# Another order of the edge preparation in a graph layer with a mixture of experts

**Profiler page.** One profiled execution on the slowest core, in us unless ns is written; L12 is line 12 of the kernel. 1 busy time (PEld: TensorE's weight loads), 2 busy tenths in 40 slices (PEclk: granted clock), 3 DMA queues, 4 the chain that ended last, 5 costly groups with the idle time before them and its releaser, 6 DMA issues.

```text
span 1555.3 us, 23883 instructions
## 1 busy us (share of the span) xinstructions
PE 1271.5 (82%) x8525; PEld 1018.0 (65%) x8525; DVE 1012.1 (65%) x2372; ACT 499.1 (32%) x1071; POOL 747.1 (48%) x658
## 2 busy tenths in 40 slices
PE   0126466899499999899999888883999999999995
PEld 0014344799489998788888777772567567657754
DVE  5786269999387777767676478885165457346436
ACT  0335352233133333333333255652312321221220
POOL 8243878788777787877777002234021122112112
PEclk9968679999799999999999987875999999999998
DMA  4636449322333323333332193222011230230200
GB/s 126 213 119 234 139 156 271 92 84 86 97 93 91 104 85 90 89 96 92 92 96 86 47 375 120 82 74 84 29 64 50 87 106 14 90 102 27 94 3 9
DMA packets 100152, 158.93 MB, mean 102 GB/s; under 512 B 19821, under 2 KB 77287, under 8 KB 99537
## 3 DMA queue, kind: packets, MB, share of 16 engines
q1 hardware_dynamic: 71492, 88.02, 16.9%
q0 software_dynamic: 27088, 68.62, 14.8%
q10 hardware_dynamic: 1472, 0.96, 0.3%
HBM read 106.26 MB, written 54.73 MB: 104 GB/s over the span
## 4 chain that ended last, share of the span: by engine, by line
PE 40%; POOL 31%; issue 10%; DVE 9%; SPq 4%; ACT 3%; DMA 3%; POOLq 0%; DVEq 0%; ACTq 0%
POOL gath L758 27%; PE pH L1018 14%; PE pR L1031 13%; DVE rows L1403 3%; PE pR L947 3%; SPq L541 2%; PE pT L810 2%; PE pR L829 2%; PE pG L969 2%; POOL gath L690 2%; PE pR L951 1%; PE pR L871 1%; PE pR L872 1%; DMA load_table<-starts 1%; PE pH L810 1%
## 5 line engine op out<-in xcount | busy, mean ns | idle before, releaser
L758 POOL DMA_INDIRECT gath<-xn_table,stage x422 | 498.2, 1181 | 131.5 <-issue 128.2
L871 PE MATMUL pR<-res,rows 128*128 128x257 f16 x1372 | 312.8, 273 | 0.7 <-DVE sums L1454 0.7
L872 PE MATMUL pR<-res,rows 128*128 128x256 f16 x1372 | 312.7, 272 | 0.0
L1403 DVE TENSOR_TENSOR rows<-key,rows 128x1568 f16<-128x1568 f16 (+1 forms) x275 | 265.9, 967 | 0.0
L796 POOL DMA_INDIRECT out_rows<-res,stage x64 | 71.5, 1117 | 394.9 <-DVE res L1655 343.3
L1403 DVE TENSOR_TENSOR rows<-lane,rows 128x1024 f16<-128x1024 f16 (+1 forms) x275 | 188.7, 686 | 8.1 <-PE pT L856 6.1
L1119 ACT ACTIVATE rows<-pH 128x392 f16<-128x392 f32 x223 | 101.1, 495 | 251.2 <-PE pH L856 251.1
L1119 ACT ACTIVATE rows<-pT 128x392 f16<-128x392 f32 x224 | 101.9, 497 | 181.7 <-PE pT L856 181.5
L871 PEld LDWEIGHTS pR<-res,rows 128*128 128x128 f16 x1372 | 133.2, 97 | 16.4 <-issue 1.1
L872 PEld LDWEIGHTS pR<-res,rows 128*128 128x128 f16 x1372 | 133.6, 97 | 13.7
L856 PE MATMUL pH<-rows 128*128 128x196 f16 x1125 | 124.1, 252 | 19.4 <-DVE rows L1403 19.0
(11 more groups left out here) (204 smaller groups left out, 1975.0 us busy)
## 6 DMA issues: line engine op xcount, KB each, us to landing
gath<-in_L_ffn_w SPq DMA_DIRECT2D x8, 1024.0 KB, 7.4
res<-in_L_ffn_w SPq DMA_DIRECT2D x8, 1024.0 KB, 7.4
slot_table<-fill SPq DMA_DIRECT2D x1, 7930.0 KB
stage<-slot_table SPq DMA_DIRECT2D x8, 910.0 KB
gath<-xn_table,stage POOLq DMA_INDIRECT x422, 3.0
code_table<-sums SPq DMA_DIRECT2D x8, 781.2 KB
rows<-in_x SPq DMA_DIRECT2D x6, 1024.0 KB, 9.7
xn_table<-res SPq DMA_DIRECT2D x6, 1024.0 KB
```

The costliest lines, as they stand in the source:

```text
L758: nc.gpsimd.indirect_dma_start(gath[:, (j % SLOTS) * COLS + k % COLS, 0:2 * D], None, xn_table, bass.IndirectOffsetOnAxis(ap=src_ix[:, k:k ...
L871: nc.tensor.matmul(pD[:, 0:CNT], of, pieces[:, h, D:D + CNT], start=first, stop=False)
L872: done = nc.tensor.matmul(pD[:, 0:D], of, pieces[:, h, 0:D], start=False, stop=last)
L1403: done = nc.vector.tensor_tensor(v.rearrange("p n (a b) -> p n a b", b=4), like[:, :].rearrange("p (a b) -> p a b", b=4).unsqueeze(1).to_b ...
```

**Old kernel.**

| what | value |
|---|---|
| median of 3 runs | 1557.72 us (1556.49 to 1563.22) |
| profiled execution, its span | 1557.08 us, 1555.3 us |
| mean granted TensorE clock | 0.926 |
| busy, share of span | PE 82%, DVE 65%, POOL 48%, ACT 32% |
| chain that ended last, by engine | PE 40%, POOL 31%, issue 10%, DVE 9%, SPq 4% |
| its largest line | POOL gath L758 27% |
| 0 to 200 us, busy (PE, DVE, ACT, POOL) | 62.56, 114.78, 66.19, 109.51 us |
| 320 to 400 us, busy (PE, DVE, ACT, POOL) | 80.00, 77.43, 27.20, 64.45 us |

**Reference program.**

```python
# N=6250 nodes, D=256; E=200000 edges sorted by dst; src random; dst dense at low node numbers
def layer(x, src, dst):                               # x: layernorm of the input
    msg_sum = segment_sum(x[src], dst, N)
    deg = segment_sum(ones(E), dst, N)
    agg = msg_sum / maximum(deg, 1)[:, None]
    f = gelu(agg @ W_l.T + b_l + x @ W_r.T)
    return layernorm(f) * gamma + beta + x
...
x = x + layer(_layernorm(x), src, dst)
x = x + experts(_layernorm(x))   # 8 experts, top 1, capacity 5N/(4*8), relu, 256 -> 1024 -> 256
```

**Change tried.**

- The first edges of rows of 200 edges are spread by products with a diagonal instead of a trip through DRAM; ScalarE takes signs against the thresholds with an accumulated sum, in place of VectorE's comparisons.
- Group starts are laid out so that a partition finds the start of the group whose chunks it reads. Tile 0's 32 groups are read directly by 32 small DMAs on SyncE. Constant rows on GpSimd are shorter.
- The bias b_l is added by a product with a row of ones on TensorE instead of on GpSimd.
- ScalarE's normalization of the next group is interleaved with the copies of the present one.
- The check that each group's edges fit its chunks still moves the starts through DRAM, in another place.
- Batches of one-hots no longer cross a change of the chunk count within a tile. The range table of the fallback is gone.

```diff
 # SyncE
-            load_x(0)
-            sp.wait_ge(room_set, 1)
-            sp.dma_start(room_table.rearrange("(a n) -> a n", a=1), room_row).then_inc(room_stored, 16)
...
+            for g in range(3):
+                load_x(g)
...
             sp.wait_ge(codes_made, 1)
-            for g in range(4, 6):
-                load_x(g)
...
             for k in range(SHIFTS):
                 at = (k * COPY_ROWS + 1) * P - k * ALIGN
                 sp.dma_start(code_table...[at:at + E]..., code_i.bitcast(I32)).then_inc(code_stored, 16)
-            sp.wait_ge(starts_found, 2)
-            sp.dma_start(start_table..., starts[:, 0, :]).then_inc(starts_stored, 16)
-            sp.dma_start(load_table..., starts[:, 1, :]).then_inc(loads_stored, 16)
-            sp.wait_ge(loads_stored, 16)
-            sp.dma_start(start_row, load_table[0:NCAP]...).then_inc(starts_ready, 16)
...
-            sp.wait_ge(chunk_row_made, len(RUNS) + 1)
-            sp.dma_start(chunk_table[2:3, :], chunk_row).then_inc(chunk_stored, 16)
-            sp.wait_ge(chunk_stored, 48)
-            sp.dma_start(chunk_in, chunk_table[2, :]...).then_inc(chunk_in_in, 16)
+            for g in range(3, 6):
+                load_x(g)
...
+            def load_first(q0):
+                sp.load(start, start_row[0:1, q0:q0 + 8])
+                for q in range(q0, q0 + 8):
+                    c = GROUP_CHUNKS[0][q]
+                    at = sp.snap(start[q - q0], min_val=P, max_val=P + E - P * c)
+                    sp.dma_start(first_codes[:, FIRST_COL[q]:FIRST_COL[q + 1]],
+                                 code_table...[bass.ds(at, P * c)].rearrange("(p c) -> p c", p=P)
+                                 ).then_inc(first_codes_in, 16)
...
+            def move_starts():
+                sp.wait_ge(starts_found, 1)
+                parts = [...]                       # four parts
+                for p, r, at, n in parts:
+                    sp.dma_start(start_table[at:at + n, :]..., starts[p, r, :]).then_inc(starts_stored, 16)
+                sp.wait_ge(starts_stored, 64)
+                sp.wait_ge(next_set, 1)
+                for p, r, at, n in parts:
...
+                    sp.dma_start(next_start[p, r, :], start_table[...]...).then_inc(next_start_in, 16)
...
                 sp.dma_start(rows_table[:, t0:t0 + nt, :], rows[:, t0:t0 + nt, 0:D]).then_inc(rows_spilled, 16)
+                if 1 <= g <= 4:
+                    if g == 1:
+                        sp.wait_ge(starts_ready, 1)
+                        sp.wait_ge(code_stored, 16 * SHIFTS)
+                    load_first(8 * (g - 1))
                 for b, h0 in enumerate(range(0, nt, HALF)):
                     n = min(HALF, nt - h0)
-                    sp.wait_ge(res_biased, t0 + h0 + n)
+                    sp.wait_ge(r_sb0, t0 + h0 + n + 2)
                     sp.dma_start(res_table[...], res_stage[:, b, 0:n, :]).then_inc(res_spilled[b], 16)
-                if g == 2:
-                    sp.wait_ge(starts_ready, 16)
+                if g == 4:
                     for u in range(3):
                         gather_ixs(u, 0)
             for u in range(3, NT - T):
                 gather_ixs(u, 1)
+            move_starts()
 # GpSimd, in the loop over groups
-                for b, h0 in enumerate(range(0, nt, HALF)):
-                    n = min(HALF, nt - h0)
-                    pool.wait_ge(r_sb0, t0 + h0 + n + 2)
-                    v = res_stage[:, b, 0:n, :]
-                    nc.gpsimd.tensor_tensor(v, v, b_l_sb..., ALU.add).then_inc(res_biased, n)
 # TensorE
+            for n in range(EN // ROW_EDGES):
+                b, at = n // HALF, n % HALF * EP
+                done = nc.tensor.matmul(pH[b][:, at:at + EP], ones[0:EP, :], spread[:, n, :], start=True, stop=True)
+            done.then_inc(firsts_ps, 1)
...
+                        nc.tensor.matmul(pR[c][:, 0:D], ones[0:1, :], b_l_sb[0:1, :], start=True, stop=False)
 # ScalarE
+            for r in range(ROUNDS):
+                for b in range(2):
+                    nc.scalar.activation(..., pH[b][:, 0:HALF * EP], ACT.Sign, bias=minus[:, r:r + 1], scale=1.0,
+                                         accum_out=signs[:, b, r:r + 1]).then_inc(signs_found, 1)
...
             for g, (t0, nt) in enumerate(GROUPS):
-                if g == 1:
-                    act.wait_ge(fill_ready, 1)
-                    spread_starts()
-                if g + 1 < len(GROUPS):
-                    normalize(g + 1)
+                more = GROUPS[g + 1][1] if g + 1 < len(GROUPS) else 0
+                if more:
+                    begin_norm(g + 1)
                 for j in range(nt + 1):
+                    if j < more:
+                        normalize(g + 1, j)
 # VectorE
-            dve.wait_ge(firsts_in, 16)
-            for r in range(ROUNDS):
-                own(nc.vector.tensor_scalar(below[:, 0:EDGE_ROWS], firsts_wide, thresholds[:, r:r + 1], None, ALU.is_lt))
-                own.wait()
-                own(nc.vector.tensor_reduce(row_found[:, 0, r:r + 1], below[:, 0:EDGE_ROWS], AX.X, ALU.add))
+            dve.wait_ge(signs_found, 2 * ROUNDS)
+            own(nc.vector.tensor_tensor(row_found[:, 0, :], signs[:, 0, :], signs[:, 1, :], ALU.add))
...
-            chunk_rows()
-            dve.wait_ge(next_start_in, 16)
+            dve.wait_ge(chunk_edges_in, 16 * PER)
+            dve.wait_ge(code_stored, 16 * SHIFTS)
+            chunk_rows(0, ROUND_CHUNKS[0], 0, 1)
+            chunk_rows(ROUND_CHUNKS[0], PER, 1, FULL + 1)
+            dve.wait_ge(by_row_made, 4)
+            first_rows()
+            dve.wait_ge(next_start_in, 64)
```

More of the change, by code:

```diff
@@ L88 @@
 GATHER_COLS = GATHER_COL[NT - T]
[L89 to L96, removed]
-TURN = 4
+NEXT = (T - 1) * TG
+FULL, REST = NEXT // P, NEXT % P
+assert REST + TG == P
+FIRST_ROUND, TILE_ROUND = FULL, FULL + 1
+ROUNDS = FULL + 2
+LATER = [c for tile in GROUP_CHUNKS[1:] for c in tile]
+ROUND_CHUNKS = [max(LATER[r * P:(r + 1) * P]) for r in range(FULL + 1)]
+ROUND_SLOT = [sum(ROUND_CHUNKS[:r]) for r in range(FULL + 2)]
+PER = ROUND_SLOT[FULL + 1]
+TURN = 4
+FIRST_COLS = TILE_CHUNKS[0]
+FIRST_COL = [sum(GROUP_CHUNKS[0][:q]) for q in range(TG + 1)]
+ROOMS = [P * c - (ALIGN - 1) for c in LATER + GROUP_CHUNKS[0]] + [P * c for c in GATHER_CHUNKS]
+ROOMS += [0] * (ROUNDS * P - len(ROOMS))
+ROOM_AT = [k for k in range(ROUNDS * P) if k == 0 or ROOMS[k] != ROOMS[k - 1]] + [ROUNDS * P]
+ROOM_RUNS = [(k, e - k, ROOMS[k]) for k, e in zip(ROOM_AT, ROOM_AT[1:])]
 PAIR_CHUNKS = [[sum(c[q * PAIR:(q + 1) * PAIR]) for q in range(PG)] for c in GROUP_CHUNKS]
@@ L117 @@
 EN = E // EP
-ROUNDS = -(-(NCAP + 1) // P)
 FB_COLS = 2
 FB_P = ROW_EDGES // FB_COLS
-assert EDGE_ROWS * ROW_EDGES == E == EP * EN and EN % ROW_EDGES == 0 and NCAP <= (P - 1) * ROUNDS
-BATCHES = [(t, c0, min(BATCH, TILE_CHUNKS[t] - c0)) for t in range(T) for c0 in range(0, TILE_CHUNKS[t], BATCH)]
+assert EDGE_ROWS * ROW_EDGES == E == EP * EN and EN % ROW_EDGES == 0
+PARTS = [(0, c0, min(PART, FIRST_COLS - c0), None, None) for c0 in range(0, FIRST_COLS, PART)]
+for t in range(1, T):
+    q, c0 = 0, 0
+    while q < TG:
+        c, m = GROUP_CHUNKS[t][q], q
+        while m < TG and GROUP_CHUNKS[t][m] == c and (m - q + 1) * c <= PART:
+            m += 1
+        PARTS.append((t, c0, (m - q) * c, q, m - q))
+        q, c0 = m, c0 + (m - q) * c
+BATCHES = [(t, c0 + k, min(BATCH, n - k)) for t, c0, n, _, _ in PARTS for k in range(0, n, BATCH)]
+PART_OF = [i for i, part in enumerate(PARTS) for _ in range(0, part[2], BATCH)]
 CHUNK_GROUP = [[q for q in range(TG) for _ in range(GROUP_CHUNKS[t][q])] for t in range(T)]
@@ L217, in leave @@
         self.n, self.off = self.start + self.per * trips, None
[L220 to L231, removed]
 def gnn_moe(nc, x, src, dst, w_l, b_l, w_r, gamma, beta, gate_w, gate_b, w1, b1, w2, b2, out):
@@ L288, in gnn_moe @@
         o += P * PER
+        first_lanes, first_keys = (stage_flat[:, o + k * FIRST_COLS // 2:o + (k + 1) * FIRST_COLS // 2].bitcast(F16)
+                                   for k in range(2))
+        assert FIRST_COLS % 2 == 0
+        o += FIRST_COLS
         src_ix = stage_flat[:, o:o + GATHER_COLS].bitcast(I32)
         o += GATHER_COLS
[L291 to L295, removed]
+        start_row = stage_flat[0:1, o:o + TG + NT - T].bitcast(I32)
+        o += TG + NT - T
+        slot_turn, chunk_turn = (stage_flat[:, o + k * PER:o + (k + 1) * PER] for k in range(2))
+        chunk_ix, chunk_shift, chunk_place = (stage_flat[:, o + k * PER:o + (k + 1) * PER].bitcast(I32) for k in range(2, 5))
+        o += 5 * PER
         assert o <= 2 * G * ROW, o
@@ L307, in gnn_moe @@
         thresholds = sb("thresholds", [P, ROUNDS])
-        row_found = sb("row_found", [P, 6, ROUNDS])
+        minus = sb("minus", [P, ROUNDS])
+        key_base = sb("key_base", [P, ROUNDS])
+        signs = sb("signs", [P, 2, ROUNDS])
+        row_found = sb("row_found", [P, 3, ROUNDS])
```

(187 more changed lines are left out.)

232 lines of the change are left out of this document (78 added, 154 removed).

**Estimate beforehand.** The prediction took the chain up to the first one-hot to set the end: it comes at about 206 us instead of 228, so 1557.7 - 22 - 2 = about 1534 us, 8 in 10 between 1512 and 1552.

**Effect.** Slower: a run takes 5.7% more time than it did.

The changed kernel takes 1650.41 us (1646.41 to 1655.52) against 1560.47 us for the kernel before, measured side by side: a ratio of 1.0572, 95% interval 1.0514 to 1.0629. It is slower by 90 us where a gain of 24 was forecast. The profiled execution took 1647.39 us, with a span of 1644.5 us. Executions judged disturbed are left out of the ratios and intervals here; only the kernel before with the one-row product has any, two of its four, and its profile is one of them.

A forecast was written before the change was run, and what follows sets the result against it.

The forecast's parts named there:

- the end moves with the first one-hot: Whole kernel: the change acts on the preparation alone, so the end moves by as much as the first one-hot, 228 to 206 us.
- a small product per tile fits into TensorE's idle time: Preparation: GpSimd's 29.4 us of bias adds go to TensorE as a small product per tile, done in idle time.
- the groups keep a pace of about 18 us, with one stall behind GpSimd's gathers: Normalization: groups at about 18 us and one stall behind 18 chunk gathers (21.4 us) end it at about 163 us.
- The strongest way to a slower time: SyncE's queue: code stores and small loads stretch groups to 24 us, first one-hot about 238, kernel 1567 us; slower 0.06.
- ScalarE's stall on the starts goes and group 1 begins at about 70 us: Preparation: signs on ScalarE and products replace both DRAM trips, so group 1 starts from about 70 us instead of about 112.
- list loads of 23 us and a trip of about 10 us stand ahead of the first one-hot: SyncE: 18 tiles' gather lists (23 us), then the starts' DRAM trip (about 10 us), put the first one-hot at 206 us.
- the 33 in my sum: From SyncE's last result store to the first one-hot: 23 us of list loads plus about 10 for the starts' trip.
- the 173 in my sum: SyncE's last result store, put at 173 us against 217.5, after normalization ends at about 163.
- A further 2 us in the sum: The last term of 1557.7 - 22 - 2; the prediction does not say where these 2 us come from.

The follow-up runs named there:

- the old order: The changed kernel, one-row product kept, but ScalarE normalizes the next group in one go ahead of the loop over tiles: 1625.68 us, ratio 1.0417.
- the two repairs: The changed kernel with the bias product made of 128 rows and the next group normalized ahead of the loop over tiles: 1561.62 us, ratio 1.0006.

**Why the prediction was wrong.**

**The measured outcome and its main cause.** The change made the kernel 90 us slower (1650.41 against 1560.47 us, ratio 1.0572) because the loop over the seven groups of tiles in the preparation got 87.9 us longer: from group 1's third tile to the last result store 180.2 us instead of 92.3. The earlier start of that tile (23.9 us) and the longer way from the last result store to the first one-hot (25.8 us) nearly cancel. Two things in the loop did it. The bias product of one row left TensorE at the lower clock (granted 0.50, 1.2 GHz) through stretches in which it worked without a pause, so a tile took 3.58 us instead of 1.1. About 1.7 us of a tile are the clock: at the higher level (2.4 GHz) one with the one-row product took 1.90 us, in the run with the old order. And ScalarE's interleaved normalization finishes the next group's pieces only after the present group's tiles, while SyncE waits for those pieces before it stores the present group's results, so ScalarE stood still at every boundary until the store landed (13.2 us idle at 138.63 us). With a 128-row product alone the kernel took 1620.07 us, with the old order alone 1625.68 us, with both 1561.62 us, which is the time of the kernel before (ratio 1.0006, 0.9983 to 1.0029).

**That the end moves with the first one-hot: right.** It came 89.8 us later, and the span grew by 89.2 us. Over all eight traces the span past the first one-hot varies between 1326 and 1338 us, so the rule holds to about 12 us, and the closer fit of these two is partly luck.

**That a small product per tile fits into TensorE's idle time: wrong, and one of the failing steps.** I put it at nothing in the sum and did not ask about the clock. The 98 instructions took 58.6 us, and the 196 beside them rose from 64.5 to 99.8 us. The same product with 128 rows has the same columns; the kernel with it took 30 us less, and a single run without the product only 5.5 us less again. The Trainium skill, page "TensorE: Matmul & The Clock Gate", Part 1, says that the throttled state is the default and that activity releases it. The trace agrees for the kernel before and for 128 rows (from 0.50 to 0.99 and to 0.95 within a group), but not for one row in the changed kernel: 18.95 busy us of 19 at 0.50.

**That the groups keep a pace of about 18 us, with one stall behind GpSimd's gathers: wrong, another failing step.** They took about 37.5 us, and no work of GpSimd stands in the chain between 100 and 330 us, so the one stall did not come. The sum has no term for the interleaving: I did not follow whom the later pieces keep waiting. SyncE's program has the next group's pieces ahead of the present results, and the new loads of the first tile stand between as well, 5.6 us for eight. The strongest way to a slower time that I named, result stores delayed by these loads to 24 us a group and 1567 us, names the right queue, but its size is too small and the clock is missing.

**That ScalarE's stall on the starts goes and group 1 begins at about 70 us: right, but another stall took its place.** Group 1's first product ran at 69.77 us. After two tiles ScalarE stood for 29.52 us until the first result stores landed, so the third tile came at 101.0 us against 124.9: 24 us won instead of the some 40 that I reckoned with (70 us against 112). The eight code stores (31.6 us) and the three input loads behind them (26.4 us) kept SyncE's queue busy until 81.6 us, the first result store was issued at 91.4 us and took 9 us to land. I had named these stores only as a way to a slower time.

**That list loads of 23 us and a trip of about 10 us stand ahead of the first one-hot: right.** 37.0 us were measured from the last result store, against the 33 in my sum. With the starts moved ahead of the lists, on top of the two repairs, the kernel took 1535.69 us, 25.9 us less (ratio 0.9828 to the kernel before). The nearness to the 1534 us forecast is luck, for the forecast had the lists first. With the two repairs and the lists first, as it was forecast, the kernel took 1561.62 us: the last result store came at 186.9 us instead of the 173 in my sum, and the gain of 24 us was not there. The first-store stall stood in that run too (until 100.4 us). That it makes up the missing 14 us was not tried. A further 2 us in the sum has no row or run behind it.

**What to carry to other kernels.**

When work moves to an engine that looks idle, ask not only for its columns but what clock the engine will have with it: a sum opened by a one-row product was cheaper with the same row spread over 128 partitions. When an order is made tighter on one engine, list every wait that stands behind the piece that now comes later; here SyncE's queue, which issues in program order, passed the delay on to stores that were ready. And put what the next stage waits for ahead of a long run of small loads on the same queue.

**What was not expected of the hardware.**

- TensorE can work without a pause at 0.50: 18.95 of 19 us in the changed kernel. The same loop with a 128-row product goes from 0.50 to 0.95 within a group.
- It isn't absolute: in the run with the old order and the one-row product the clock rose at about 222 us, and a tile then took 1.90 us. In the kernel before with the one-row product one execution showed 59 us at 0.50. What decides this stays open.
- The granted clock printed for the first 120 us of the changed kernel is 1.00, but four products with W_r take 2.0 us there as they do later at 0.50 and 0.86 at full speed; in the kernel before with the one-row product it reads 1.00 until about 216 us at the same durations. The record seems to begin late, and durations tell the level.
